# Routed attention block: the maximum over the keys turned and spread by VectorE instead of TensorE

## The edit

The four calls of `turn_max` and `spread_max` on TensorE are gone, and with them the bank for the turned maximum. VectorE transposes `most` in 32x32 blocks, reduces each block's rows, gathers the four 32-partition groups of results on partitions 0 to 31 by copies, reduces these, copies the result back to the other three groups, and transposes it in 32x32 blocks, broadcast along its blocks, into the bank that `shift` reads. The small results lie in columns of `most`. `finish_tile(0)` comes after the first two shifts of the second half and no longer before them.

```diff
             def reduce_max(n):
 
+                quads = P // LO
+                top = slice((1 + quads) * E, (2 + quads) * E)
+                dve.wait_ge(max_step, (n + 1) * (NT - 1))
+                dve.transpose(most_turned[:], most[:]).then_inc(max_turned, 1)
                 dve.wait_ge(max_turned, n + 1)
-                dve.tensor_reduce(mq[:], ps[:, MAX_BANK, :].rearrange("p (t k) -> p t k", t=TH), AX.X,
+                dve.tensor_reduce(most[:, 0:E], most_turned[:].rearrange("p (b k) -> p b k", k=LO), AX.X,
+                                  ALU.max).then_inc(block_max, 1)
+                dve.wait_ge(block_max, n + 1)
+                for g in range(quads):
+                    dve.tensor_copy(most[0:LO, (1 + g) * E:(2 + g) * E], most[g * LO:(g + 1) * LO, 0:E]).then_inc(max_gathered, 1)
+                dve.wait_ge(max_gathered, (n + 1) * quads)
+                dve.tensor_reduce(most[0:LO, top], most[0:LO, E:(1 + quads) * E].rearrange("p (g b) -> p b g", g=quads), AX.X,
                                   ALU.max).then_inc(max_done, 1)
                 dve.wait_ge(max_done, n + 1)
-                dve.tensor_copy(most_wide[:], mq[:].unsqueeze(2).to_broadcast([P, TH, P])).then_inc(max_wide, 1)
+                for g in range(1, quads):
+                    dve.tensor_copy(most[g * LO:(g + 1) * LO, top], most[0:LO, top]).then_inc(max_copied, 1)
+                dve.wait_ge(max_copied, (n + 1) * (quads - 1))
+                dve.transpose(ps[:, SPREAD_BANK, :].rearrange("p (b k) -> p b k", k=LO),
+                              most[:, top].unsqueeze(2).to_broadcast([P, BANK // LO, LO])).then_inc(max_spread, 1)
...
             for c in range(NT + LAG):
-                if c == 0:
+                if c == 2:
                     finish_tile(0)
...
-            def turn_max(n):
-                pe.wait_ge(max_step, (n + 1) * (NT - 1))
-                for t in range(TH):
-                    mm = pe.transpose(ps[:, MAX_BANK, t * P:(t + 1) * P], most[:, t * P:(t + 1) * P], ident[:])
-                mm.then_inc(max_turned, 1)
-
-            def spread_max(n):
-
-                pe.wait_ge(max_wide, n + 1)
-                for t in range(TH):
-                    mm = pe.transpose(ps[:, SPREAD_BANK, t * P:(t + 1) * P], most_wide[:, t, :], ident[:])
-                mm.then_inc(max_spread, 1)
-
...
-                    if piece == 0 and c == TH:
-                        turn_max(1)
...
-                if u == first_v:
-                    turn_max(0)
-                if u == first_v + 1:
-                    spread_max(0)
...
-                if i == 0:
-                    spread_max(1)
```

More of the change, by code:

```diff
@@ L79, in routed_attention_block @@
     ROUTER_BANKS = (7, 3)
-    MAX_BANK, SPREAD_BANK = 2, 3
+    SPREAD_BANK = 3
     DEN_BANKS = (4, 7)
@@ L105, in routed_attention_block @@
         most = sb("most", [P, BANK], F32)
-        most_wide = sb("most_wide", [P, TH, P], F32)
+        most_turned = sb("most_turned", [P, BANK], F32)
         w2raw = sb("w2raw", [P, HC, LO], F32)
@@ L121, in routed_attention_block @@
         minus_half = sb("minus_half", [P, 2], F32)
-        mq = sb("mq", [P, TH], F32)
         rden = sb("rden", [P, NT], F32)
@@ L125, in routed_attention_block @@
         sm = sb("sm", [P, 4, NT], F32)
-        sb("skew_high", [P, SKEW], F32)
+        sb("skew_high", [P, SKEW + 8], F32)
         with ExitStack() as dies:
@@ L215, in routed_attention_block @@
         max_turned = sem("max_turned")
+        block_max = sem("block_max")
+        max_gathered = sem("max_gathered")
         max_done = sem("max_done")
-        max_wide = sem("max_wide")
+        max_copied = sem("max_copied")
         max_spread = sem("max_spread")
```

## The program it belongs to

```python
xn = layernorm(x)                                   # x: [8, 1024, 512]
q, k, v = xn @ Wq.T, xn @ Wk.T, xn @ Wv.T
weights = softmax(q @ k.T / sqrt(512), axis=-1)     # [8, 1024, 1024]
s = weights @ v
scores = (relu(xn @ W1 + b1) @ W2 + b2) * sigmoid(tanh(xn @ Wg1 + bg1) @ Wg2 + bg2)
top = argmax(softmax(scores))                       # one of 16 experts for each token
g = silu(xn * expert_scales[top] + expert_biases[top])
out = x + s * g
```

## Baseline

| what | value |
|---|---|
| time, median of 3 runs | 186.14 us (186.04 to 186.19) |
| time of the profiled execution | 186.32 us |
| its span, slowest core | 184.5 us |
| TensorE matmul busy | 177.6 us (96%), 824 instructions |
| VectorE busy | 117.8 us (64%), 221 instructions |
| ScalarE busy | 67.2 us (36%) |
| GpSimd busy | 50.9 us (28%) |
| chain that ended last | 90% TensorE |
| granted clock of TensorE, all cores | 0.996 to 1.0 |

### One profiled run, no edit

One profiled execution on the slowest core, in us unless ns is written; L12 is line 12 of the kernel. 1 busy time (PEld: TensorE's weight loads), 2 busy tenths in 40 slices (PEclk: granted clock), 3 DMA queues, 4 the chain that ended last, 5 costly groups with the idle time before them and its releaser, 6 DMA issues.

```text
span 184.5 us, 2168 instructions; the slowest of 8 cores (182.9 to 184.5 us)
## 1 busy us (share of the span) xinstructions
PE 177.6 (96%) x824; PEld 147.0 (80%) x824; DVE 117.8 (64%) x221; ACT 67.2 (36%) x114; POOL 50.9 (28%) x43
## 2 busy tenths in 40 slices
PE   6798999999999999999999999999999999999992
PEld 6486788888888888888878888888888888888892
DVE  2569779557212485517886998999424999951151
ACT  4226951631342222222535766635210775000000
POOL 1264923291000000532420554600000399100000
PEclk9999999999999999999999999999999999999998
DMA  7899830000000000197872001960000101021111
GB/s 154 193 293 319 284 134 0 0 0 4 0 0 2 0 0 0 46 239 166 210 191 60 4 0 27 208 220 2 4 0 0 57 0 59 33 84 57 57 57 57
DMA packets 7466, 14.84 MB, mean 80 GB/s; under 512 B 1440, under 2 KB 1952, under 8 KB 7328
## 3 DMA queue, kind: packets, MB, share of 16 engines
q1 hardware_dynamic: 6160, 10.25, 18.7%
q0 software_dynamic: 1152, 4.19, 9.5%
q10 hardware_dynamic: 144, 0.26, 0.5%
HBM read 12.61 MB, written 2.10 MB: 80 GB/s over the span
## 4 chain that ended last, share of the span: by engine, by line
PE 90%; DMA 5%; SPq 2%; DVE 1%; issue 0%
PE ps L741 59%; PE ps L849 24%; DMA xn<-x 5%; PE ps L753 2%; PE ps L766 1%; PE ps L808 1%; SPq L246 1%; SPq L243 1%; PE ps L824 1%; PE ps L831 0%; PE ps L817 0%; SPq L242 0%; DVE st L480 0%; DVE xn L633 0%; DVE xn L491 0%
## 5 line engine op out<-in xcount | busy, mean ns | idle before, releaser
L849 PE MATMUL ps<-V_hi,PT_hi 128*128 128x512 f32 (+1 forms) x72 | 26.6, 370 | 0.0
L849 PE MATMUL ps<-V_hi,PT_lo 128*128 128x512 f32 (+1 forms) x72 | 26.4, 366 | 0.0
L849 PE MATMUL ps<-V_lo,PT_hi 128*128 128x512 f32 (+1 forms) x72 | 26.3, 366 | 0.0
L741 PE MATMUL ps<-yT_hi,xnT_hi 128*128 128x512 f32 x64 | 25.0, 391 | 0.0
L741 PE MATMUL ps<-yT_hi,xnT_lo 128*128 128x512 f32 x64 | 24.9, 389 | 0.0
L741 PE MATMUL ps<-yT_lo,xnT_hi 128*128 128x512 f32 x64 | 24.9, 389 | 0.0
L333 POOL DMA_INDIRECT rows<-expert_table,expert x8 | 8.6, 1074 | 44.0 <-DVE expert L576 33.0
L346 POOL TENSOR_TENSOR total<-total,st_keys 128x512 f32<-128x512 f32 x12 | 18.4, 1534 | 8.0 <-ACT st_keys L416 7.2
L401 ACT ACTIVATE st_keys<-ps 128x512 f32<-128x512 f32 x16 | 9.6, 598 | 27.7 <-PE ps L741 27.7
L469 DVE TENSOR_TENSOR PT_lo<-st_keys,PT_hi 128x512 fp32r<-128x512 f32 x16 | 18.7, 1183 | 0.0
L597 DVE TENSOR_TENSOR most<-most,st_keys 128x512 f32<-128x512 f32 x12 | 8.3, 692 | 12.2 <-ACT st_keys L401 11.8
(11 more groups left out here) (108 smaller groups left out, 342.7 us busy)
## 6 DMA issues: line engine op xcount, KB each, us to landing
xres<-x SPq DMA_DIRECT2D x1, 2048.0 KB, 11.3
out<-xres SPq DMA_DIRECT2D x7, 256.0 KB, 2.2
xn<-x SPq DMA_DIRECT2D x4, 256.0 KB, 8.2
w1g_raw<-W1g SPq DMA_DIRECT2D x4, 256.0 KB, 8.5
xn<-x SPq DMA_DIRECT2D x1, 1024.0 KB, 10.7
wv_raw<-WvT SPq DMA_DIRECT2D x1, 1024.0 KB, 11.1
wq_raw<-Wq SPq DMA_DIRECT2D x3, 256.0 KB, 7.5
wk_raw<-Wk SPq DMA_DIRECT2D x3, 256.0 KB, 7.7
```

What stands on the lines that cost most here:

```text
L741: mm = pe.matmul(dst, stat(a, k), mov(m, k), start=(k == 0 and s == 0), stop=(k == KC - 1 and s == 2))
L849: mm = pe.matmul(dst, PT[n][a][:, c, first:first + P], V[m][:, c, cols], start=(c == 0 and s == 0), stop=(c == NT - 1 and s == 2))
```

## A guess before measuring

The prediction took TensorE to bound the kernel where the change acts. Four transpose groups of 0.46, 0.55, 0.45 and 0.45 us sum to 1.9 us saved, with nothing coming back from VectorE: 184.3 us, range 183.8 to 185.1.

## On the chip

Faster: a run takes 0.82% less time than it did.

| what | before | after |
|---|---|---|
| time, median of 20 executions | 186.15 us | 184.50 us |
| lowest time | 185.93 us | 183.98 us |
| ratio after to before | | 0.9918, 95% interval 0.9893 to 0.9944 |
| span of the profiled execution | 184.5 us | 182.5 us |
| TensorE instructions, busy | 824, 177.6 us | 808, 176.7 us |

The kernel became 0.8% faster. The lowest times differ by 1.95 us and the medians by 1.65 us. In 6 of the 20 executions of the kernel after, a single core took over 183.5 us where the cores' median over all executions is 181.8 us, and such a core sets the time of its execution. Without these six the median is 184.33 us.

What follows compares the result with a forecast made beforehand.

Steps and rivals of the forecast that it cites:

- The main cause: TensorE's stream, without waits around the first half's maximum, loses four groups of four transposes: 1.9 us off the path setting the end.
- The price of a group: TensorE around the maximum: four transposes cost 0.46 us by the starts, the other groups 0.55, 0.45 and 0.45 us.
- The size of the gain in the median: Whole kernel: 1.9 us saved on TensorE, for a time of 184.3 us; chance 0.93 of being faster.
- The rate of VectorE's transpose: VectorE, new transposes for the maximum: 0.7 us for one of 512 elements, estimated from 0.31 us for 128.
- The time of VectorE's chain: VectorE, each half: two transposes, two reductions and seven small copies take about 3.5 us, against 1.1 us before.
- The slack: First half, splits of V: four accumulation banks leave TensorE room for about 5 us of delay; VectorE adds 2.4 us.
- The way to a slower kernel: While V is computed, VectorE lags, late shifts hold ScalarE's splits, TensorE waits over 1.9 us: near 188 us; slower, chance 0.03.
- The second half: VectorE no longer waits 1.8 us for TensorE; its chain runs from 137.2 to near 140.7, and nothing returns to TensorE.

## Review

### Why the prediction was right, and where a term was off

**The main cause.** The time fell because sixteen transposes left TensorE's stream, which sets the end without a gap. On one and the same core the stretch from 63 us, where the longest unbroken run of units begins (a unit is twelve 128x512 products), to the last VectorE rows shrank from 117.57 to 115.56 us, 2.01 us, and on the other seven by the same. With only sixteen transposes put back on TensorE, for which nothing waits, and everything else of the change kept, the kernel took 186.30 us, 0.9995 of the kernel before, and the stretch was 117.48 us. So 1.92 us are the transposes themselves, and 0.09 us is a wait for VectorE that one old group had. No other part of the change contributes that can be measured: with the finish of the first output tile back ahead of the shifts the kernel took 184.28 us and its stretch was 115.56 us.

**The price of a group, right and slightly low.** The step was that four transposes cost 0.46 us, read as the distance between the starts of the products around them less the usual spacing, and 1.9 us for the four, one of them with a short wait for VectorE. The stretches give 2.01 us. The missing 0.1 us sits in the products behind a group: the unit of twelve behind one took 2.75 us and not 2.72. The transposes' own durations, 0.27 us each and 4.4 us for sixteen, would have said more than twice too much, as they overlap. The Trainium skill, in TensorE: Matmul & The Clock Gate, Part 4: PE-mode transpose, tells of about 275 ns for a 128x128 bf16 transpose in one kernel's context. This trace's fp32 ones, with a median of 272 ns, agree. In the stream one costs 0.12 us (1.92 / 16).

**The size of the gain in the median.** Predicted 184.3 us, measured 184.50 us. The lowest times differ by 1.95 us, as the stretch says; the medians differ by 1.65 us. A part of this is that in 6 of the 20 executions of the kernel after one core took about 2 us longer than the others; without these six the medians would differ by 1.82 us. Five of the six cores had a granted clock of 0.989 to 0.991 in that execution, but cores with 0.989 or 0.990 took only 182.2 to 182.5 us in others. The kernel before has such cores too, with 186.0 and 186.3 us at 0.991. What held them up is open, as none was profiled, and so is whether six in 20 is more than chance. The long executions make the gain in the median smaller, and the price of the groups, 0.1 us too low, had made the forecast gain smaller too. That these two partly cancel is luck.

**The rate of VectorE's transpose, right.** It was priced at 0.7 us for 128x512 from a 32x128 one of 0.31 us; the two took 0.707 and 0.726 us, the second with its output in PSUM. The Trainium skill, in VectorE: DVE Perf Modes, The three transpose paths, says that VectorE turns 32x32 blocks by themselves and not a whole 128x128 tile. The trace agrees in what has to follow the first transpose: four copies, a second reduction and three copies, which with their gaps took 1.7 us (97.08 to 98.75).

**The time of VectorE's chain, a little low.** 3.5 us a half was the estimate for the transposes, reductions and copies in a row, and 3.9 us the measure (95.62 to 99.50). The operations themselves took 3.55 us a half (7.1 us of busy time in all for two), as estimated; the gaps between them, 0.35 us, were left out of the sum.

**The slack, right.** It was said that four banks leave TensorE room for a delay of about 5 us. VectorE splits each V tile out of its bank before TensorE may take the bank again, and with the chain ahead of them the splits of the second, third and fourth V tile start 1.9 us later, counted from the start of the stretch. They end 4.3, 3.3 and 3.0 us before TensorE takes the bank, so the fourth tile is the tight one, and 1.9 and 3.0 make about the 5 us. The whole margin there went from 6.0 us (104.65 to 110.65 before) to 3.0, as TensorE, rid of two groups, also comes 1 us sooner.

With the chain done twice in each half, 3.9 us more of VectorE each time, the stretch was 1.02 us longer and the kernel took 185.39 us: a wait of 0.54 us and the gaps around it. With it done four times in the first half the wait was 7.28 us, and the kernel took 194.16 us. The way to a slower kernel that was named, VectorE too late for the banks with ScalarE's splits held behind the late shifts, is thus real. ScalarE made the third tile's high part only behind an exponential that had waited 4.33 us for the first shift. The change stayed about 3 us away from a loss.

**The second half, right.** VectorE no longer waits for TensorE there, and the first shift moved from 143.24 to 140.31 us, on cores whose stretches start at 63.52 and 63.82. Part of that is the finish of the first output tile, which now comes behind two shifts: with it back ahead of them the first shift started at 142.17. None of this reached the end, since the last split of the weights was early before as well. The chain was to run from 137.2 to about 140.7 and ran from 136.42 to 140.28: it started earlier, as TensorE had lost two groups by then.

### What to carry to other kernels

When TensorE's stream has no gap, a few small transposes in it cost what the starts of their neighbours show, here about 0.5 us for four, and moving them to an engine with idle time pays even if that engine needs more time for the work (3.9 us here against 1.1 us of its own before). Before such a move, follow the late results of the busier engine to the buffers that TensorE wants next, and not the first one alone: here the fourth V tile had less in hand than the second. The time between is the slack, and doubling the new work in an experiment shows how near its edge is. Do not price a transpose by its duration in the trace.

### What the runs showed that was not expected

- A long wait costs more than itself. With VectorE's chain done four times in the first half, behind 7.28 us without a matmul, the granted clock was 0.50 for 112 to 116 us and the 96 products behind it took 2.7 us more than in the kernel after. Behind the wait of 0.54 us of the doubled chain it stayed at 1.00. Full clock was back by 118 us, in a stretch in which TensorE was busy without a break.
- VectorE got eleven operations in place of two in each half, 7.1 us for both halves (sum of the busy times of the six groups of the chain) where there were 2.3 us (two reductions of 0.69 and two copies of 0.43), and yet its busy time grew by only 1.8 us. The sixteen low parts of the weights took 18.7 us before and 15.5 us after, on every core. In the kernel before some of them lie beside GpSimd's additions and take longer, as its timeline shows:

```profile
101.61 1.29 POOL L346 TENSOR_TENSOR total<-st_keys 128x512 f32<-128x512 f32 x1 [6.79 <-ACT st_keys L416]
101.65 1.80 DVE L469 TENSOR_TENSOR PT_lo<-st_keys,PT_hi 128x512 fp32r<-128x512 f32 x1
...
104.58 0.68 DVE L469 TENSOR_TENSOR PT_lo<-st_keys,PT_hi 128x512 fp32r<-128x512 f32 x1
...
104.80 1.61 POOL L346 TENSOR_TENSOR total<-total,st_keys 128x512 f32<-128x512 f32 x1 [1.89 <-ACT st_keys L416]
```

The split that starts just behind an addition took 1.80 us. The one that starts 0.22 us ahead of one took 0.68 us, and there the addition took 1.61 us and not 1.29. The GPSIMD Engine Reference of the Trainium skill, section 1. Specifications, says that GpSimd shares its SBUF interfaces with VectorE and that the two contend when a VectorE instruction has two SBUF inputs, as these have; the rows agree. Beside the V units three splits took 1.8 us before (at 101.65, 106.65 and 112.09) and one after (at 103.85), so the new order of operations avoids some of these meetings. No run tests that by itself, and it lies off the path that sets the end.
